# Seven table columns fetched row by row instead of six, with the row fetches of ScalarE spread over two more tiles and VectorE rounding more of x

**Profile.** How to read it: one execution, slowest core, us unless ns; L and a number is a source line. 1 busy time by engine, 2 the same in 40 slices (tenths; PEclk the granted TensorE clock), 3 DMA queues, 4 the chain that set the end, 5 groups by cost and what they waited for, 6 DMA issues and landing times.

```text
span 275.5 us, 4898 instructions
## 1 busy us (share of the span) xinstructions
PE 242.0 (88%) x1168; PEld 191.0 (69%) x1168; DVE 128.1 (47%) x308; ACT 84.9 (31%) x157; POOL 193.1 (70%) x210
## 2 busy tenths in 40 slices
PE   0177679999999879999799798998899999998996
PEld 0155447788887758878588586877688887886785
DVE  2866664675633614336252353327151534254653
ACT  3799983423120302113030221204030222213151
POOL 4777777777777777777777777777777777777300
PEclk9999997999999999999999999999999999999999
DMA  6899997363234432333334332443333332443200
GB/s 183 265 258 245 292 313 152 25 110 28 29 29 34 31 30 29 27 30 37 30 25 35 32 30 25 30 37 29 27 30 29 30 26 28 29 28 27 23 0 2
DMA packets 13253, 18.58 MB, mean 67 GB/s; under 512 B 5540, under 2 KB 6952, under 8 KB 13224
## 3 DMA queue, kind: packets, MB, share of 16 engines
q0 software_dynamic: 6464, 6.74, 29.9%
q10 hardware_dynamic: 3384, 7.91, 8.6%
q1 hardware_dynamic: 3376, 3.63, 4.8%
HBM read 18.25 MB, written 0.00 MB: 66 GB/s over the span
## 4 chain that ended last, share of the span: by engine, by line
PE 20%; ACTq 14%; issue 9%; POOL 8%; DMA 3%; ACT 1%; DVE 1%; POOLq 0%
ACTq L267 10%; PE acc L374 8%; POOL emb L329 8%; ACTq L262 4%; PE acc L382 4%; DMA emb<-in_table,rows 3%; PE acc L482 1%; PE xT L356 1%; ACT x_hi L626 1%; PE Z L436 1%; PE acc L487 1%; PE Z L442 1%; PE Z L437 1%; PE xT L423 1%; DVE pair_rest L853 1%
## 5 line engine op out<-in xcount | busy, mean ns | idle before, releaser
L329 POOL DMA_INDIRECT emb<-in_table,rows x202 | 192.2, 952 | 64.0 <-issue 61.1
L374 PE MATMUL acc<-w_hi,x_hi 128*128 128x512 f32 x208 | 89.5, 430 | 8.2 <-ACT x_hi L626 8.1
L374 PE MATMUL acc<-w_lo,x_hi 128*128 128x512 f32 x208 | 83.6, 402 | 0.0
L382 PE MATMUL acc<-w_hi,x_lo 128*128 128x512 f32 x208 | 67.5, 401 | 0.0
L626 ACT ACTIVATE x_hi<-xT 128x256 fp32r<-128x256 f32 (+1 forms) x50 | 17.9, 357 | 148.0 <-PE xT L356 88.3
L374 PEld LDWEIGHTS acc<-w_hi,x_hi 128*128 128x128 f32 x208 | 40.1, 193 | 20.5 <-ACT x_hi L626 12.7
L834 DVE TENSOR_TENSOR x_lo<-xT,x_hi 128x256 fp32r<-128x256 f32 (+1 forms) x58 | 22.9, 394 | 65.4 <-ACT x_hi L626 64.9
L382 PEld LDWEIGHTS acc<-w_hi,x_lo 128*128 128x128 f32 x208 | 39.6, 191 | 9.5
L374 PEld LDWEIGHTS acc<-w_lo,x_hi 128*128 128x128 f32 x208 | 40.3, 194 | 6.3
L356 PE MATMUL xT<-ident,emb 128*128 128x128 f32 x104 | 22.3, 287 | 22.2 <-DMA emb<-in_table,rows 21.8
L356 PEld LDWEIGHTS xT<-ident,emb 128*128 128x128 f32 x104 | 13.4, 144 | 32.3 <-DMA emb<-in_table,rows 15.7
(11 more groups left out here) (106 smaller groups left out, 232.9 us busy)
## 6 DMA issues: line engine op xcount, KB each, us to landing
raw<-in_W ACTq DMA_DIRECT2D x15, 512.0 KB, 5.8
raw<-in_table SPq DMA_DIRECT2D x348, 0.3 KB
emb_early<-in_table SPq DMA_DIRECT2D x256, 0.3 KB
emb<-in_table,rows POOLq DMA_INDIRECT x202, 3.4
raw<-in_table ACTq DMA_DIRECT2D x164, 0.3 KB
raw<-in_W SPq DMA_DIRECT2D x3, 512.0 KB, 6.8
emb<-in_w_num SPq DMA_DIRECT2D x1, 504.8 KB, 4.3
raw<-in_v_num SPq DMA_DIRECT2D x1, 416.0 KB, 3.8
```

Of the source, the lines that this page charges most:

```text
L329: pool.indirect_dma_start(emb[p][:, f * ROW:(f + 1) * ROW], None, table, bass.IndirectOffsetOnAxis(ap=rows[p][:, f:f + 1], axis=0),).then_ ...
L374: pe.matmul(acc[p][h][:, :], x_hi[slot(t, p, g)][:, n * P:(n + 1) * P], w[:, k, h * BANK:(h + 1) * BANK], start=False, stop=False)
L382: mm = pe.matmul(acc[p][h][:, :], x_lo[slot(t, p, g)][:, n * P:(n + 1) * P], w1_hi[:, k, h * BANK:(h + 1) * BANK], start=False, stop=ends ...
```

**Old kernel.**

| | before |
|---|---|
| time, median of 3 runs (lowest to highest) | 277.23 us (276.93 to 277.35) |
| the profiled execution's own time | 277.29 us |
| its span | 275.5 us |
| busy: TensorE matmul (PE) | 242.0 us, 88% |
| busy: GpSimd (POOL) | 193.1 us, 70% |
| busy: VectorE (DVE) | 128.1 us, 47% |
| busy: ScalarE (ACT) | 84.9 us, 31% |
| indirect gathers of GpSimd | 202, mean 952 ns |
| row DMAs issued by SyncE, by ScalarE | 604, 164 |

**Computes.**

```python
fid = jnp.arange(26)[None, :]
lin = bias + x_num @ w_num + lin_cat[fid, x_cat].sum(axis=1)
vn = x_num[:, :, None] * v_num[None, :, :]
vc = v_cat[fid, x_cat]                                   # 1024 x 26 x 64
v = jnp.concatenate([vn, vc], axis=1)
sum_v = v.sum(axis=1)
interactions = 0.5 * (sum_v * sum_v - (v * v).sum(axis=1)).sum(axis=1, keepdims=True)
deep_in = jnp.concatenate([x_num, vc.reshape(vc.shape[0], -1)], axis=1)   # 1024 x 1677
h = jax.nn.relu(deep_in @ W1 + b1)                       # 1024
h = jax.nn.relu(h @ W2 + b2)                             # 512
h = jax.nn.relu(h @ W3 + b3)                             # 256
return lin + interactions + h @ Wo + bo
```

**Patch.**

- A seventh column is fetched by rows: the last tile has two of them (fields 24 and 25), so that GpSimd makes 201 gathers.
- SyncE fetches 616 rows and ScalarE 280. ScalarE fetches in the tiles 2 to 7 (before: 2 to 5), up to 24 rows behind group 0 and up to 28 behind group 4 (before: 24 and 17). The offsets are packed per engine, so that each of these is one run; before, a run ended wherever a column or a block of 32 examples did.
- VectorE rounds the groups 1, 2, 4, 5, 6 of x in the tiles 2 to 5 (before: 1 and 4), the groups 1, 2, 4, 5, 6, 7 in tile 6 and 1, 2 in tile 7 (before: none in both).
- Offsets for SyncE and for ScalarE are two arrays, each worked out by VectorE; the one for ScalarE follows the row numbers of all tiles. Two scratch areas now lie in `h`.

```diff
-ALONE = [(t, FIELDS - 1) for t in range(2, TILES)]
+ALONE = [(2, FIELDS - 1), (3, FIELDS - 1), (4, FIELDS - 1), (5, FIELDS - 1), (6, FIELDS - 1), (7, FIELDS - 2),
+         (7, FIELDS - 1)]
-BY_SP = [P, P, 96, 80, 80, 92]
+BY_SP = [P, P, 96, 80, 92, 0, 92]
-RUNS = P // RUN
+SP_PARTS = 4
+SP_PART = 5 * RUN
+SP_ROWS = [(c, b) for c, n in enumerate(BY_SP) for b in range(n)]
+ACT_FETCHES = [(c, b) for c, n in enumerate(BY_SP) for b in range(n, P)]
-ACT_ROWS = {0: 24, 4: 17}
-X_BY_VECTOR = (1, 4)
-ACT_TILES = range(2, TILES - 2)
+ACT_ROWS = {0: 24, 4: 28}
+X_BY_VECTOR = {**{t: (1, 2, 4, 5, 6) for t in range(2, TILES - 2)}, TILES - 2: (1, 2, 4, 5, 6, 7), TILES - 1: (1, 2)}
+ACT_TILES = range(2, TILES)
...
-            runs = [(c, b, min(b + RUN, n)) for c, n in enumerate(BY_SP) for b in range(0, n, RUN)]
-            for run in runs[:BATCHES_TO_VECTORS]:
-                load_alone(sp, mybir.EngineType.SP, *run)
+            def load_runs(k0, k1):
+                for n in range(k0 * RUN, min(k1 * RUN, len(SP_ROWS)), RUN):
+                    q, i = divmod(n, SP_PART)
+                    m = min(RUN, len(SP_ROWS) - n)
+                    load_alone(sp, mybir.EngineType.SP, rows_alone[q:q + 1, i:i + m], SP_ROWS[n:n + m])
...
-                n1 = min(n0 + ACT_ROWS[g], len(away))
+                n1 = min(n0 + ACT_ROWS[g], len(ACT_FETCHES))
-                while n0 < n1:
-                    c, b = away[n0]
-                    n = min(RUN - b % RUN, n1 - n0)
-                    load_alone(act, mybir.EngineType.Activation, c, b, b + n)
-                    n0 += n
+                if n0 < n1:
+                    load_alone(act, mybir.EngineType.Activation, rows_away[:, n0:n1], ACT_FETCHES[n0:n1])
...
+            def x_own(t, p, g):
+                if g not in X_BY_VECTOR.get(t, ()):
+                    x_part(t, p, g)
...
+            def row_offsets_act():
+                dve.wait_ge(rows_alone_ready, 1)
+                fields = [ALONE[c][1] for c, _ in ACT_FETCHES]
+                cuts = [0] + [n for n in range(1, len(fields)) if fields[n] != fields[n - 1]] + [len(fields)]
+                row_offsets(rows_away, cat_away_loaded, away_step, rows_away_ready,
+                            [(a, b, fields[a]) for a, b in zip(cuts, cuts[1:])])
...
             take_rows(1, 1)
+            row_offsets_act()
             for g in range(GROUPS):
```

More of the change, by code:

```diff
@@ L73, with deepfm @@
 BATCHES_BEFORE = {4: 2, 5: 5, 6: 7, 7: 10}
-ACT_ROWS = {0: 24, 4: 17}
-X_BY_VECTOR = (1, 4)
-ACT_TILES = range(2, TILES - 2)
-def deepfm(nc, table, x_cat, x_cat_alone, x_num_rows, x_num, v_num, w_num, W1, W2, W3, vectors, out):
+ACT_ROWS = {0: 24, 4: 28}
+X_BY_VECTOR = {**{t: (1, 2, 4, 5, 6) for t in range(2, TILES - 2)}, TILES - 2: (1, 2, 4, 5, 6, 7), TILES - 1: (1, 2)}
+ACT_TILES = range(2, TILES)
+def deepfm(nc, table, x_cat, x_cat_alone, x_cat_away, x_num_rows, x_num, v_num, w_num, W1, W2, W3, vectors, out):
     with ExitStack() as ctx:
@@ L100, in deepfm @@
         cat = sb("cat", [P, TILES * FIELDS], I32)
-        wrap = sb("wrap", [P, TILES * FIELDS], I32)
         first_row = sb("first_row", [P, FIELDS], I32)
-        rows_alone = sb("rows_alone", [RUNS, len(ALONE) * RUN], I32)
+        rows_alone = sb("rows_alone", [SP_PARTS, SP_PART], I32)
+        rows_away = sb("rows_away", [1, len(ACT_FETCHES)], I32)
         emb_early = sb("emb_early", [P, EARLY_ALONE * ROW])
@@ L112, in deepfm @@
         h1, h2 = h[:, 0:H1], h[:, H1:]
+        wrap = h1[:, 0:TILES * FIELDS].bitcast(I32)
+        spare = h2[0:SP_PARTS, 0:max(SP_PART, len(ACT_FETCHES))].bitcast(I32)
         hT_hi = [sb(f"hT_hi{s}", [P, BANK], F32R) for s in range(2)]
@@ L153, in deepfm @@
         rows_alone_ready = sem("rows_alone_ready")
+        cat_away_loaded = sem("cat_away_loaded")
+        away_step = sem("away_step")
+        rows_away_ready = sem("rows_away_ready")
         alone_loaded = [sem(f"alone_loaded{c}") for c in range(len(ALONE))]
@@ L257, in deepfm, with load_alone @@
         table_bytes = table.bitcast(U8).rearrange("n e -> (n e)")
-        def load_alone(engine, kind, c, b0, b1):
-            q, i = divmod(b0, RUN)
+        def load_alone(engine, kind, offsets, wanted):
             found = nc.values_load_multi_w_load_instructions(
-                rows_alone[q:q + 1, c * RUN + i:c * RUN + i + b1 - b0], engines=[kind], min_val=0,
-                max_val=(len(ALONE_FIELDS) * VOCAB - 1) * ROW_BYTES,
+                offsets, engines=[kind], min_val=0, max_val=(len(ALONE_FIELDS) * VOCAB - 1) * ROW_BYTES,
                 skip_runtime_bounds_check_because="VectorE clamps the row numbers")[1]
-            for b, at in enumerate(found, b0):
+            for (c, b), at in zip(wanted, found):
                 engine.dma_start(emb_alone(c, c + 1)[b:b + 1, :].bitcast(U8),
@@ L275, in _ @@
             sp.dma_start(rows_alone[:, :], x_cat_alone).then_inc(cat_alone_loaded, 16)
+            sp.dma_start(rows_away[:, :], x_cat_away).then_inc(cat_away_loaded, 16)
             def load_xnum(t, p):
@@ L285, in _ @@
             sp.wait_ge(rows_alone_ready, 1)
-            runs = [(c, b, min(b + RUN, n)) for c, n in enumerate(BY_SP) for b in range(0, n, RUN)]
-            for run in runs[:BATCHES_TO_VECTORS]:
-                load_alone(sp, mybir.EngineType.SP, *run)
+            def load_runs(k0, k1):
[3 more added lines that the diff above has]
+                    load_alone(sp, mybir.EngineType.SP, rows_alone[q:q + 1, i:i + m], SP_ROWS[n:n + m])
+            load_runs(0, BATCHES_TO_VECTORS)
             sp.dma_start(vectors_all[:, :], vectors.to_broadcast((P, H2 + H3))).then_inc(vectors_loaded, 16)
-            for run in runs[BATCHES_TO_VECTORS:BATCHES_TO_NUMBERS]:
-                load_alone(sp, mybir.EngineType.SP, *run)
+            load_runs(BATCHES_TO_VECTORS, BATCHES_TO_NUMBERS)
             sp.wait_ge(w_lo_ready, CHUNKS)
@@ L294, in _ @@
             sp.dma_start(xnum_rows, x_num_rows).then_inc(num_loaded, 16)
-            late, done = runs[BATCHES_TO_NUMBERS:], 0
+            done = BATCHES_TO_NUMBERS
             for t in range(2, TILES):
-                for run in late[done:BATCHES_BEFORE.get(t, 0)]:
-                    load_alone(sp, mybir.EngineType.SP, *run)
-                done = max(done, BATCHES_BEFORE.get(t, 0))
+                if t in BATCHES_BEFORE:
+                    load_runs(done, BATCHES_TO_NUMBERS + BATCHES_BEFORE[t])
+                    done = BATCHES_TO_NUMBERS + BATCHES_BEFORE[t]
                 sp.wait_ge(xnum_ready, t - 1)
                 load_xnum(t, t % 2)
-            for run in late[done:]:
-                load_alone(sp, mybir.EngineType.SP, *run)
+            load_runs(done, len(SP_ROWS))
             sp.wait_ge(y_ready, TILES)
@@ L640, in squares @@
                                ACT.Square, accum_out=emb_sq[:, :]).then_inc(sq_done, 1)
-            away = [(c, b) for c, n in enumerate(BY_SP) for b in range(n, P)]
             def fetch(t, g):
@@ L648, in fetch @@
                 n0 = (t - ACT_TILES[0]) * sum(ACT_ROWS.values()) + sum(ACT_ROWS[a] for a in ACT_ROWS if a < g)
-                n1 = min(n0 + ACT_ROWS[g], len(away))
+                n1 = min(n0 + ACT_ROWS[g], len(ACT_FETCHES))
                 if n0 == 0:
-                    act.wait_ge(rows_alone_ready, 1)
-                while n0 < n1:
-                    c, b = away[n0]
-                    n = min(RUN - b % RUN, n1 - n0)
-                    load_alone(act, mybir.EngineType.Activation, c, b, b + n)
-                    n0 += n
+                    act.wait_ge(rows_away_ready, 1)
+                if n0 < n1:
+                    load_alone(act, mybir.EngineType.Activation, rows_away[:, n0:n1], ACT_FETCHES[n0:n1])
             def bring_home(t, p):
@@ L678, in tile @@
                 split_chunks(0)
-                x_part(t, p, 0)
+                x_own(t, p, 0)
                 fetch(t, 0)
                 split_chunks(1)
-                if t not in ACT_TILES:
-                    x_part(t, p, 1)
+                x_own(t, p, 1)
                 split_chunks(2)
-                x_part(t, p, 2)
+                x_own(t, p, 2)
                 h_part(3 * t, hT[:, :], hT_hi[0][:, :])
                 split_chunks(3)
-                x_part(t, p, 3)
+                x_own(t, p, 3)
                 if first:
@@ L693, in tile @@
                 squares(1 - p)
-                if t not in ACT_TILES:
-                    x_part(t, p, 4)
+                x_own(t, p, 4)
                 if t in ALONE_OF and t < TILES - 1:
@@ L698, in tile @@
                 fetch(t, 4)
-                x_part(t, p, 5)
+                x_own(t, p, 5)
                 if t == TILES - 1:
@@ L702, in tile @@
                 for g in range(6, len(blocks(t))):
-                    x_part(t, p, g)
+                    x_own(t, p, g)
             act.wait_ge(wnum_loaded, 16)
@@ L748, in row_numbers @@
                                          op0=ALU.max, op1=ALU.add).then_inc(done, 1)
```

(40 more changed lines are left out.)

**After the run.** The edit hardly moved the run time (+0.47%).

The changed kernel took 278.97 us, the median of four runs (277.80 to 282.20), against 277.15 us before (276.93 to 277.35): the ratio is 1.0047, with a 95% interval of 1.0027 to 1.0067. In a second comparison, with ten runs, it took 279.58 us (276.85 to 282.87) against 276.96 us before; the ratio there is 1.0061 (1.0028 to 1.0094). It is slower by 0.5 to 0.6%, and its runs scatter over 4 to 6 us. The kernel before stayed within 0.4 us in the first comparison, and within 2.5 us in 25 runs of the second. Runs over 1.5% above the fastest of their kernel (one of the four, three of the ten) count in these medians and spreads, but are left out of the ratios as disturbed.

The account below looks back on a forecast made before the run. GpSimd's gathers were taken to set the pace, 31.3 us for 25 in a tile. Gathers gave 0 to -0.3 us and two thin margins 0 to +1 us, likeliest +0.2 us: 277.4 us, between 276.6 and 278.9 us.

Parts of the forecast that it names:

- both margins: ScalarE's tile, 31.1 us against 31.3 by gathers, and SyncE's last column, home just before TensorE turns it: together 0 to +1 us.
- The gather that goes: Tile 7, field 24: issued at 254.49, behind TensorE's wait for field 19, so its 1.25 us count 0.
- A smoother start of tile 7's gathers: Start of tile 7: besides the 0 for the removed gather, at most 0.3 us gained.
- ScalarE's fetch of 28 rows, 12.6 us: ScalarE, behind the copy home: about 9.3 us for rows plus 3.3 for register loads, ending some 2 us after h1 is wanted.
- The tile time of 31.1 us by ScalarE: ScalarE's estimated time per tile, against 31.3 us by the gathers: just hidden, now in tile 6 too.
- SyncE's last row, 256.2 us, home near 258.6 us: End of SyncE's queue: 12 more rows at 0.39 us from 251.5; column home before TensorE's turn at 259.02, up to 1 us to lose.
- this second margin: Tile 7's last column by SyncE: home near 258.6, TensorE turns it at 259.02, with up to 1 us to lose.

**Why the prediction was right, and where it was not.**

**Main cause.** SyncE's stream of row DMAs, which never rests, comes 6 us later than before (last row at 257.58 instead of 251.51 us): 12 more rows at 0.4 us, and a start 1.3 us later. It holds ScalarE's copy home of tile 6's column for 2.46 us; the fetch of 28 rows behind that copy ends at 234.43 us; and TensorE stands 2.82 us for h1 at the start of tile 7, with too little slack left behind it. That wait isn't the only way to lose: with 12 of SyncE's rows moved from tile 6's column to tile 7's, it was gone, TensorE stood 0.82 us for tile 7's own copy home instead, and the ratio to the kernel before stayed at 1.0050 (1.0016 to 1.0084). With 24 of SyncE's rows left out, and ScalarE's fetches and VectorE's rounding untouched, the ratio was 0.9996 (0.9975 to 1.0017) instead of 1.0061 (1.0028 to 1.0094), and the runs lay within 1.1 us; the runs behind the 1.0061 had lain within 3.7 us. As far as these intervals tell, this is the whole difference. The gathers are not it: in the trace of the changed kernel no matmul waits for one after 218 us. How it is shared between waiting and clock is seen only in single traces: the first trace of the changed kernel (span 276.0 us) accounts for 0.5 us, without a fall of the clock in tile 7; one with 11 of ScalarE's rows moved from tile 6 to tile 7 (span 278.0 us) lost 1.7 us of full clock after a wait in tile 7. The two traces of the changed kernel are of executions of 277.80 and 281.56 us and none lies near its median, so for the median the share of the clock is argued.

**Direction and size.** I had put 277.4 us as the likeliest, 0.2 us above before, in a range of 276.6 to 278.9, and gave "within 0.2%" the larger chance (0.45, against 0.38 for slower). The ratio of 1.0047 on 277.15 us gives 278.45 us: inside the range, but 1 us above the likeliest case, and clearly slower. The second comparison's 1.0061 gives 278.8 us, and the plain median of the first four runs, 278.97 us, lies just above the range. My sum ended at +1 us for both margins together, and the measured loss is 1.3 us, or 1.7 by the second comparison. The width of the range held it, with no term of mine behind that width: in so far it was luck.

**The gather that goes.** I counted 0 for it, since TensorE last waits for the gather of field 19 and the one removed comes behind that. This was right: the kernel before without that gather alone took 276.68 us, ratio 0.9991 (0.9980 to 1.0002), that is 0.3 us less, where 1.25 us would have been saved had it been on the path.

**A smoother start of tile 7's gathers, at most 0.3 us.** In the trace the gather of field 19 went out 0.4 us earlier than before (250.25 against 250.69), and with SyncE's 24 rows left out 0.6 us earlier (250.06), for a span of 274.8 us. In the medians of that run (277.34 against 277.13 us) nothing of it is seen.

**ScalarE's fetch of 28 rows, 12.6 us.** This term was mis-sized: 9.3 us for the rows was right (9.61 measured), but the register load for them took 1.9 us and not 3.3, and it vanishes behind the squares and the copy home when nothing is waited for. In the tiles 3 to 5 the rows go out within 0.3 us behind that copy, and the fetch ended before TensorE wanted h1, in tile 5 by 1.2 us. The tile time of 31.1 us by ScalarE was therefore no limit. In tile 6 the wait of 2.46 us for SyncE brought the load out into the open again: the first row went out 1.98 us after the start of the copy, instead of 0.29. Together that is 4.15 us, against a margin of 1.2.

**SyncE's last row, 256.2 us, home near 258.6 us.** Right in kind: it went out at 257.58, and the column was home at 258.69 to 259.00 us. I missed 1.3 us of it, the later start: VectorE's offsets for ScalarE, 1.5 us at 11 us, delay the split of the weights, for which SyncE waits at 58 us (this start moved by 2.1 us between the traces of kernels with these offsets, and no run tested them alone). Once tile 6's rows were taken earlier, this second margin cost what I had feared, TensorE standing for 0.8 us, at 259.80.

**The step that failed** is that I checked SyncE's stream at its end alone. The same delay meets tile 6's column, 92 rows instead of 80 behind a later start, and there a fetch of 28 rows and h1 stand behind the copy home. I had both margins in hand, ScalarE's and SyncE's, as sums of "0 to +1 us" that don't touch; in the changed kernel the loss arises where the two meet. With tile 6's rows fetched earlier it arose at the end of the stream after all, and was no smaller (ratio 1.0050).

**TensorE's clock** I left out. The change gathers TensorE's idle time into fewer, longer waits (four of 1.0 to 1.7 us between 155 and 200 us before; one of 2.26 us and none other over 0.7 after), and after that one the granted clock fell to 0.58 between 165 and 168 us, where before it stood at 1.00. The Trainium skill, page "TensorE: Matmul & The Clock Gate", section "HAM oscillation — how this bites in real kernels", describes such a course: waits for DMA between stretches of products let the clock drop, so that the next stretch starts at half rate. The trace agrees behind the wait of 2.26 us, with 0.58; it shows no fall behind the 2.82 us at the start of tile 7, where the clock stayed at 1.00. What a fall costs depends on where it comes. In tile 4 it is taken up by the next wait for a gather: with 24 of SyncE's rows left out the clock fell there too (0.72), and nothing was lost (ratio 0.9996). In tile 7 no later wait for a gather takes it up.

**What to carry to other kernels.**

A queue that never rests is checked at every point where somebody waits for it, not at its end: a delay at its start and each item added shift all later ones. When a wait moves onto an in-order engine, add up what stands behind it there, as 2.5 us of waiting became 4.2 us together with the register load that it uncovered. And work taken off a path that another engine binds leaves TensorE with longer single waits instead of shorter time; near the end of the kernel such a wait can be paid in full, and a fall of the clock on top.

**What the runs showed of the hardware that I had not expected.**

- A queue's register load runs beside the engine's running work, but did not begin before a semaphore wait ahead of it was over: one of 28 offsets, 1.9 us long, began at 188.2 us beside the squares (0.3 us from the copy's start to the first row), and another at 223.1 us, when the copy ahead of it had got its row (1.98 us).
- The clock does not fall at every wait of a given length: it stayed at 1.00 after 2.82 us (changed kernel, 235 us) and fell after 2.26 us (the same trace, 165 us); in another execution of the same kernel it fell to 0.50 after 3.36 us. Behind a wait of 1.91 us for the rounded h2 in tile 7, in the run with 11 rows moved, it took away 1.7 us of full clock.
- A row of 260 bytes costs SyncE 0.39 us of queue time (168 rows in 65.67 us), whether ScalarE fetches beside it or not: 0.39 us as well with ScalarE's fetches of those tiles left out (65.05 us). The Trainium skill, page "DMA: Bandwidth & Descriptors", section "Rules for kernel authors", says that many small transfers pay mostly overhead and should be joined into one large one. The trace agrees: 128 single rows take SyncE 50 us of its queue, and one gather of 128 such rows takes GpSimd 1.25 us.
